# Last layer's scores from the normalised rows, norms centred during the power and finished by two engines, and fillers in layer 2's first two waits

## The diff under test

- Every norm centres the rows while GpSimd takes the power. After it VectorE scales the first half of the tiles and ScalarE the second; the two halves are evicted by ScalarE and VectorE (the first norm of the kernel keeps one evicting engine). The bias addition on GpSimd starts after the centring.
- The fillers of a norm are 6 instead of 10 (8 in the last layer's later norms, 6 instead of 13 in its first).
- The last layer projects no keys. While its first norm is computed, the key weights are transposed (`turn_keys`). The queries of four groups at a time are projected in one bank, multiplied by the turned key weights of each head (`own_absorbed`), and the scores are one full-precision product of that with `h_self`, the normalised rows. Queries and keys are no longer split there. The values of the first tile are projected ahead of the first scores, the others one step earlier than before.
- The copy of the weighted sums into `att` comes first in ScalarE's step instead of last (`keep_weighted`), in both wide layers. Of the output product's chunks, 2 are computed during the last tiles instead of 7 (layer 2) and 6 (layer 3), and the others behind the last tile.
- Layer 2 has 2 fillers ahead of its first projection, and 5 between its first projections and its first scores.

```diff
-WARM_NORM, WARM_OWN, WARM_FIRST, WARM_START, WARM_SPLIT, WARM_CROSS, WARM_MIXED = 10, 13, 4, 6, 4, 4, 4
+WARM_NORM, WARM_OWN, WARM_FIRST, WARM_START, WARM_SPLIT, WARM_CROSS, WARM_MIXED = 6, 6, 4, 6, 4, 4, 4
+WARM_LATE = 8
+WARM_PROJECTED, WARM_SCORED = 2, 5
...
+BATCH = GROUPS64 // 2
+QUERIES_AT, ABSORBED_AT = 4, 6
 TRANSPOSE_AFTER = 4
+CHUNKS_AHEAD = 2
...
+        self.values_ahead = 0 if self.nq > 1 else 1
+        self.values_at = range(2, 2 + NT) if self.nq > 1 else range(NT - 1)
+    def values_of(self, w):
+        return w - self.values_at[0] + self.values_ahead
...
+        k_turned = w2[:, 0:GROUPS64 * D].rearrange("p (c n) -> p c n", n=D)
+        q_own = w2[:, GROUPS64 * D:2 * GROUPS64 * D].rearrange("p (c n) -> p c n", n=P)
+        q_absorbed = w2[:, 2 * GROUPS64 * D:END2 - sum(weight_width(2, name) for name in FEED)].rearrange(
+            "p (b i q) -> p b i q", b=2, i=UNITS)
...
                 else:
-                    pool.wait_ge(ln_xhat, tiles_before(s, i) + norm_tiles(s, i))
+                    norm_wait(pool, ln_centred, s, i)
...
             def norm_rows(s, i):
-                norm_wait(dve, ln_rstd, s, i)
                 rows = stream(s, i) if i else x[:, :, :]
                 for t in range(norm_tiles(s, i)):
-                    ve.tensor_scalar(x_hat[:, t, :], rows[:, t, :], mv[:, t, 0:1], rstd[:, t:t + 1],
-                                     ALU.subtract, ALU.mult).then_inc(ln_xhat, 1)
-                mm.skip(norm_banks(s, i))
+                    last = ve.tensor_scalar(x_hat[:, t, :], rows[:, t, :], mv[:, t, 0:1], None, ALU.subtract)
+                last.then_inc(ln_centred, 1)
+                norm_wait(dve, ln_centred, s, i)
+                norm_wait(dve, ln_rstd, s, i)
+                for t in range(first_tiles(s, i)):
+                    ve.tensor_scalar(x_hat[:, t, :], x_hat[:, t, :], rstd[:, t:t + 1], None, ALU.mult).then_inc(ln_first, 1)
+                for half in range(norm_banks(s, i)):
+                    use = mm.take()
+                    if evicted_by_vector(s, i, half):
+                        use.filled(dve)
+                        ve.tensor_scalar((h_t if i else h_self)[:, 2 * P * half:2 * P * (half + 1)], use.ps[:, 0:2 * P],
+                                         vec[s][:, V_G + i:V_G + i + 1], vec[s][:, V_B + i:V_B + i + 1],
+                                         ALU.mult, ALU.add).then_inc(use.free, 1)
...
+            def turn_keys():
+                for half in range(2):
+                    use = mm.take()
+                    use.filled(act)
+                    sc.copy(k_turned[:, BATCH * half:BATCH * half + BATCH, :],
+                            use.ps[:, :].rearrange("p (c n) -> p c n", n=D)).then_inc(use.free, 1)
             def norm_columns(s, i):
                 if (s, i) in FOLD_BEFORE:
                     fold(*FOLD_BEFORE[s, i])
+                if (s, i) == (OWN, 0):
+                    turn_keys()
                 n = norm_tiles(s, i)
+                norm_wait(act, ln_centred, s, i)
+                norm_wait(act, ln_rstd, s, i)
+                for t in range(first_tiles(s, i), n):
+                    sc.activation(x_hat[:, t, :], x_hat[:, t, :], ACT.Identity, scale=rstd[:, t:t + 1]).then_inc(ln_last, 1)
                 for half in range(norm_banks(s, i)):
                     use = mm.take()
+                    if evicted_by_vector(s, i, half):
+                        continue
                     use.filled(act)
                     at = slice(2 * P * half, P * min(n, 2 * half + 2))
                     sc.activation((h_t if i else h_self)[:, at], use.ps[:, 0:at.stop - at.start], ACT.Identity,
...
+            def own_queries(batch):
+                use = mm.take()
+                use.filled(act)
+                sc.activation(q_own[:, BATCH * batch:BATCH * batch + BATCH, :], use.ps[:, :].rearrange("p (c q) -> p c q", q=P),
+                              ACT.Copy, scale=SCALE64).then_inc(use.free, 1)
+            def own_absorbed(batch):
+                use = mm.take()
+                use.filled(act)
+                sc.copy(q_absorbed[:, batch, 0, :], use.ps[:, :]).then_inc(use.free, 1)
+                mm.skip(1)
...
+            def keep_weighted(s, tiles, w):
+                done = w - tiles.finish_after
+                if done >= 0 and done % tiles.per_group == 0:
+                    g = done // tiles.per_group
+                    use = pv.take(counted=False)
+                    pv_step.wait(act, s, (g + 1) * tiles.per_group // tiles.half - 1)
+                    sc.copy(att[:, g, 0:tiles.columns], use.ps[:, 0:tiles.columns]).then_inc(use.free, 1)
...
-                wide_queries(s, 0)
-                wide_keys(s, 0)
+                if s == OWN:
+                    own_queries(0)
+                    wide_values(0, (0,))
+                    own_absorbed(0)
+                    wide_values(0, (1,))
+                else:
+                    wide_queries(s, 0)
+                    wide_keys(s, 0)
                 for w in range(tiles.count + tiles.finish_after):
+                    keep_weighted(s, tiles, w)
...
+            def turn_keys():
+                weights_here(OWN, "k1")
+                for half in range(2):
+                    use = mm.take()
+                    use.writable(pe)
+                    for c in range(BATCH):
+                        last = te.transpose(use.ps[:, P * c:P * c + P],
+                                            weight(OWN, "k1")[:, P * (BATCH * half + c):P * (BATCH * half + c) + P], ident)
+                    last.then_inc(use.full, 1)
+                    keys_turned.append(use)
...
                 uses, n = [], norm_tiles(s, i)
                 for half in range(norm_banks(s, i)):
                     use = mm.take()
                     use.writable(pe)
                     if half == 0:
-                        keep_warm(use.ps[:, :], {(0, 0): WARM_FIRST, (OWN, 0): WARM_OWN}.get((s, i), WARM_NORM))
+                        keep_warm(use.ps[:, :], {(0, 0): WARM_FIRST, (OWN, 0): WARM_OWN, (OWN, 1): WARM_LATE,
+                                                 (OWN, 2): WARM_LATE}.get((s, i), WARM_NORM))
                     for t in range(2 * half, min(n, 2 * half + 2)):
-                        pe.wait_ge(ln_xhat, tiles_before(s, i) + t + 1)
+                        rows_scaled(pe, s, i, t)
                         last = te.transpose(use.ps[:, P * (t % 2):P * (t % 2) + P], x_hat[:, t, :], ident)
                     last.then_inc(use.full, 1)
...
+            def own_queries(batch):
+                use = mm.take()
+                use.writable(pe)
+                for c in range(BATCH):
+                    g = BATCH * batch + c
+                    last = mul(use.ps[:, P * c:P * c + P], weight(OWN, "q1")[:, P * g:P * g + P], h_own[:, :])
+                last.then_inc(use.full, 1)
+                return use
...
+            def own_absorbed(batch, projected):
+                uses = [mm.take() for _ in range(UNITS)]
+                for use in uses:
+                    use.writable(pe)
+                projected.emptied(pe)
+                keys_turned[batch].emptied(pe)
+                for c in range(BATCH):
+                    g = BATCH * batch + c
+                    for i, rows in enumerate(HEAD_ROWS):
+                        last = mul(uses[i].ps[:, P * c:P * c + P], k_turned[rows, g, :], q_own[rows, g, :])
+                        if c + 1 == BATCH:
+                            last.then_inc(uses[i].full, 1)
+                absorbed.append(uses)
+            def own_scores(g, i):
+                if g % BATCH == 0:
+                    absorbed[g // BATCH][i].emptied(pe)
+                use = st.take()
+                use.writable(pe)
+                at = P * (g % BATCH)
+                mul(use.ps[:, :], q_absorbed[:, g // BATCH, i, at:at + P], h_self[:, :]).then_inc(use.full, 1)
...
             def wide_attention(s, normed):
                 tiles, first, transposed, weighted = WideTiles(s), first_tile(s), [], []
+                pv.idle(pe)
+                if s != OWN:
+                    keep_warm(lone_ps[1][:, :], WARM_PROJECTED)
                 for use in normed:
                     use.emptied(pe)
                 weights_here(s, "q1", "k1")
-                wide_queries(s, 0)
-                wide_keys(s, 0)
+                if s == OWN:
+                    projected = own_queries(0)
+                    wide_values(s, 0, (0,))
+                    own_absorbed(0, projected)
+                    wide_values(s, 0, (1,))
+                else:
+                    wide_queries(s, 0)
+                    wide_keys(s, 0)
+                    keep_warm(lone_ps[1][:, :], WARM_SCORED)
                 for w in range(tiles.count + tiles.finish_after):
...
-                        if g + 1 < GROUPS64:
-                            if w % tiles.per_group == tiles.queries_at:
-                                wide_queries(s, g + 1)
```

(140 more changed lines are left out.)

10 lines of the change are left out of this document (6 added, 4 removed).

## What the kernel has to compute

```python
def _ln(x, g, b):
    m = jnp.mean(x, axis=-1, keepdims=True)
    v = jnp.var(x, axis=-1, keepdims=True)
    return (x - m) * jax.lax.rsqrt(v + EPS) * g + b

def _attn(xq, xc, Wq, Wk, Wv, Wo, bo):
    q = (xq @ Wq).reshape(B, N, HEADS, D_HEAD)       # 16 heads of 64
    k = (xc @ Wk).reshape(B, S, HEADS, D_HEAD)
    v = (xc @ Wv).reshape(B, S, HEADS, D_HEAD)
    scores = jnp.einsum('bnhd,bshd->bhns', q, k) * scale
    attn = jax.nn.softmax(scores, axis=-1)
    return jnp.einsum('bhns,bshd->bnhd', attn, v).reshape(B, N, HEADS * D_HEAD) @ Wo + bo
...
x = _attn(_ln(x, g1, b1), _ln(x, g1, b1), Wq1, Wk1, Wv1, Wo1, bo1) + x
x = _attn(_ln(x, g2, b2), context, Wq2, Wk2, Wv2, Wo2, bo2) + x
x = _geglu_ff(_ln(x, g3, b3), Wp, bp, Wf, bf) + x
```

## The kernel as it stood

| what | value |
|---|---|
| median of 3 runs | 509.41 us (509.3 to 509.93) |
| time of the profiled execution | 508.82 us |
| its span on the slowest core (core 5) | 507.0 us |
| spans of the eight cores | 486.3 to 507.0 us |
| PE busy | 468.6 us (92%) |
| DVE, ACT, POOL busy | 308.6, 271.0, 188.7 us |
| the chain that ended last | PE 72%, DVE 15%, issue 6%, ACT 4% |

### Its profile

One profiled execution on the slowest core, in us unless ns is written; L12 is line 12 of the kernel. 1 busy time (PEld: TensorE's weight loads), 2 busy tenths in 40 slices (PEclk: granted clock), 3 DMA queues, 4 the chain that ended last, 5 costly groups with the idle time before them and its releaser, 6 DMA issues.

```text
span 507.0 us, 8074 instructions; the slowest of 8 cores (486.3 to 507.0 us)
## 1 busy us (share of the span) xinstructions
PE 468.6 (92%) x2889; PEld 278.0 (55%) x2889; DVE 308.6 (61%) x827; ACT 271.0 (53%) x507; POOL 188.7 (37%) x215
## 2 busy tenths in 40 slices
PE   3898889989999999999899999999999999899786
PEld 1343334546654444556556666666768475556654
DVE  7699885473366766372456777766741644658533
ACT  1146778344336775335577676677650343587413
POOL 5547799531300100121134655455640320134400
PEclk9899999999999999999988888888888899999999
DMA  5258310000230100040421011111000001000000
GB/s 127 97 158 221 85 63 0 3 0 1 62 123 4 43 1 1 18 150 1 155 74 41 20 24 43 43 41 43 1 1 1 0 26 59 1 1 1 1 0 6
DMA packets 13193, 22.10 MB, mean 44 GB/s; under 512 B 2786, under 2 KB 6114, under 8 KB 13154
## 3 DMA queue, kind: packets, MB, share of 16 engines
q1 hardware_dynamic: 13154, 21.58, 14.7%
HBM read 15.74 MB, written 2.16 MB: 35 GB/s over the span
## 4 chain that ended last, share of the span: by engine, by line
PE 72%; DVE 15%; issue 6%; ACT 4%; POOL 1%; DMA 1%; SPq 0%; DVEq 0%; ACTq 0%; POOLq 0%
PE pair L1381 42%; PE pv L1381 13%; PE pair L1706 8%; PE st L1381 4%; DVE m_row L911 3%; DVE att L915 2%; PE st L1551 2%; DVE k_hi L994 1%; PE pair L1412 1%; DVE probs L1048 1%; DVE c_max L1047 1%; DMA w<-in_w_q 1%; ACT probs_t L1213 1%; PE st L1600 1%; PE pair L1803 1%
## 5 line engine op out<-in xcount | busy, mean ns | idle before, releaser
L704 POOL TENSOR_TENSOR probs<-probs,r_wide 128x512 f32<-128x512 f32 x80 | 82.6, 1040 | 89.3 <-DVE r_wide L1027 88.6
L1381 PE MATMUL pair<-k_hi,q_stack 64*128 64x512 f32 (+4 forms) x182 | 62.5, 501 | 4.6 <-DVE k_hi L994 2.2
L1381 PE MATMUL pair<-zeros_bf,id_bf 128*128 128x512 bf16 x251 | 66.2, 389 | 0.4 <-ACT probs_t L1213 0.4
L1381 PE MATMUL pv<-probs_t,v 128*64 128x256 f32 (+3 forms) x576 | 59.0, 382 | 3.9 <-ACT att L1312 3.9
L674 POOL TENSOR_TENSOR rstd<-var_eps,power 128x4 f32<-128x4 f32 (+1 forms) x12 | 11.3, 944 | 129.6 <-DVE var_eps L846 129.6
L1706 PE MATMUL pair<-consts,probs 128*128 128x128 f32 x320 | 54.5, 302 | 0.0
L1023 DVE TENSOR_REDUCE m_wide<-pair 128x1 f32<-128x512 f32 x54 | 37.1, 687 | 25.6 <-PE pair L1381 25.1
L1706 PEld LDWEIGHTS pair<-consts,probs 128*128 128x128 f32 x320 | 42.2, 152 | 18.1 <-issue 10.2
L1299 ACT ACTIVATE probs<-pair,m_wide 128x512 f32<-128x512 f32 x54 | 37.3, 691 | 26.0 <-DVE m_wide L1023 25.3
L1381 PEld LDWEIGHTS pv<-probs_t,v 128*64 128x64 f32 (+1 forms) x576 | 30.9, 135 | 26.4 <-ACT att L1312 6.0
L1381 PEld LDWEIGHTS pair<-k_hi,q_stack 64*128 64x128 f32 (+1 forms) x182 | 23.6, 192 | 34.7 <-issue 24.7
(11 more groups left out here) (197 smaller groups left out, 901.6 us busy)
## 6 DMA issues: line engine op xcount, KB each, us to landing
stack_parts<-k_lo SPq DMA_DIRECT2D x16, 128.0 KB
w<-in_w_q SPq DMA_DIRECT2D x4, 512.0 KB, 4.9
w<-in_w_o SPq DMA_DIRECT2D x4, 512.0 KB, 8.1
q_stack<-q_stack SPq DMA_DIRECT2D x14, 128.0 KB, 2.4
k_lo<-k_lo SPq DMA_DIRECT2D x14, 128.0 KB, 2.3
w<-in_w_w SPq DMA_DIRECT2D x3, 512.0 KB, 7.7
w<-in_w_w SPq DMA_DIRECT2D x5, 256.0 KB, 6.9
q_stack<-stack_parts SPq DMA_DIRECT2D x8, 128.0 KB, 2.4
```

Of the source, the lines that this page charges most:

```text
L704: g.tensor_tensor(probs[:, k, :], probs[:, k, :], r_wide[:, k:k + 1].broadcast_to([P, T]), ALU.mult).then_inc(weights_scaled, 1)
L1381: return te.matmul(dst, lhs, rhs, start=start, stop=stop)
```

## Timing with the edit

New time over old: 0.9951, so close to no change.

| what | before | after |
|---|---|---|
| median | 509.12 us (6 runs, 507.72 to 509.93) | 506.39 us (6 runs, 504.63 to 506.63) |
| ratio after / before | | 0.9951, 95% interval 0.9932 to 0.997 |
| profiled execution | 508.82 us | 504.63 us (the lowest of the six) |
| span of its slowest core | 507.0 us (core 5) | 502.8 us (core 4) |
| span of its fastest core | 486.3 us (core 1, clock 1.000) | 481.8 us (core 3, clock 0.996) |

The time fell by 2.7 us, about half a per cent, where 10.5 us were forecast. 506.39 us lies outside the range of 493.0 to 503.5. A seventh run of the changed kernel took 526.63 us, with the cores of one die at mean clocks of 0.845 to 0.898, and is left out of the median as a slow one.

The account below looks back on a forecast made before the run. TensorE was taken to bound the kernel, with rows around a norm waiting for one four-engine chain. Norms 7, last attention 3 and later chunks and fillers 0.5 sum to 10.5 us, so 499.0 us, range 493.0 to 503.5.

Parts of the forecast that it names:

- The norms: Around nine four-tile norms on the path: hidden centring, halved scaling (about 0.5 us) and evictions (about 0.45) save 0.8 us each.
- a little contention: In the norms: all that GpSimd's bias addition was expected to cost, already allowed for in the 0.8 us a norm.
- The fillers: In nine norms: fillers of some 0.23 us shrink from 10 to 6, so TensorE gives the time back, 7 us.
- The last attention: In the last layer's attention: waiting goes while TensorE's work stays equal, which makes 3 us.
- fewer waits: In the last attention: waits for the first key split and late ones, such as 1.37 us for a copy, go; 3 us.
- cheaper scores: In the last attention: two full-precision products without key projections bring a group of two heads from 4.63 to near 4.0 us.
- folded queries: In the last attention: they come on top of the groups, in two batches of about 2.5 us.
- equal within 1 us: In the last attention: TensorE's work was to stay the same to within 1 us.
- new fillers: In layer 2: the added fillers fit into its waits and cost nothing.
- The clock: Rival in the last attention: denser work keeps 0.81, adding 11 to 12 us, time 511; slower in all was given 0.06.
- 482 us: Whole kernel: the time would be near this if the clock did not fall at all; held unlikely.
- behind it: After the last attention: later output chunks and shorter fillers in the last norms give 0.5 us.

## Looking back

### Why the prediction was wrong

**The main cause.** The change lets GpSimd's bias addition (1.26 us) start right behind the power, just before VectorE starts to scale the centred rows. VectorE is then held until the addition ends. Its two tiles take 1.40 or 1.41 us instead of 0.48 in seven of the eight norms from layer 0's second to layer 2's third, and 2.21 us in layer 1's first. With nothing changed but the addition's place, behind VectorE's scaling, the kernel took 496.19 us where the changed kernel took 505.29 and the kernel before 508.35, on the same chip. So the collision, with all that followed from it, costs 9.1 us, three times what the whole change brought there. Cores at full clock show the same: 486.3 us before, 481.8 with the change, 471.9 with the addition moved. Stage by stage, moving the addition took 0.80 to 0.96 us off each of the seven stages that begin with one such norm, close to the 0.93 us by which VectorE was held (1.41 less 0.48), and 3.02 us off the eighth, layer 1's attention, which the part on the fillers explains. In the last layer's first norm, where the addition comes later in both kernels, the stage did not change (49.76 and 49.79 us).

**The norms: forecast 0.8 us saved in each of nine, 7 us in all.** This is the step that failed. The prediction listed the savings rightly (centring behind the power, scaling and eviction by two engines), then booked the bias addition as "a little contention". The trace of the kernel before has the addition at 1.26 us and the diff has its new start; the two were not set side by side. Layer 2's first norm on core 1 of the kernel before:

```profile
243.84 1.02 POOL L674 TENSOR_TENSOR rstd<-var_eps,power 128x4 f32<-128x4 f32 x1 [9.35 <-DVE var_eps L846]
...
244.90 1.12 DVE L852 TENSOR_SCALAR x_hat<-x,mv,rstd 128x128 f32<-128x128 f32 x4 [1.13 <-POOL rstd L674]
...
246.09 1.26 POOL L684 TENSOR_TENSOR x<-x,bias 128x512 f32<-128x512 f32 x1 [1.23 <-DVE x_hat L852]
246.17 1.02 ACT L1145 ACTIVATE h_self<-pair,vec 128x256 f32<-128x256 f32 x2 [1.36 <-PE pair L1412]
```

From the power's start to the end of the last eviction it took 3.35 us before (243.84 to 247.19), 3.72 with the change (247.49 to 251.21), and 2.79 with the addition moved (240.54 to 243.33), each on a core at full clock. The six stages that begin with one such norm and hold no self attention grew by 0.00 to 0.96 us with the change, 2.6 us in all. With the addition moved five of them were 0.33 to 0.86 us shorter than before and one 0.05 us longer, 2.7 us shorter in all. The forecast of 7 us was thus too high even for a free VectorE. With the addition moved the kernel took 482.38 us, and with the norms done as before and the rest of the change kept 487.27, on one chip. So the new norms, with their 6 fillers, are worth 4.9 us there, about 0.5 us a norm. One part of the difference is that ScalarE's two tiles take 0.69 us where VectorE's take 0.48; the rest was not taken apart.

**The fillers: forecast that TensorE gives back the time of four.** It gave back none. With 10 fillers in the changed kernel TensorE still waited 0.33 us for the scaled rows of layer 2's first norm, and the stages were as long as with 6. What 6 did was to leave it idle longer. It is otherwise where the addition is moved: there TensorE waits only 0.26 us behind its 6 fillers, and four more of some 0.22 us would have lasted longer than that wait (an estimate from these rows). In layer 1's first norm two memsets of 0.94 and 0.95 us follow GpSimd's addition, and the second scaled tile waited for the first of them as well:

```profile
134.29 1.26 POOL L718 TENSOR_TENSOR x<-x,bias 128x512 f32<-128x512 f32 x1
...
134.43 2.21 DVE L891 TENSOR_SCALAR x_hat<-x_hat,rstd 128x128 f32<-128x128 f32 x2 [0.43 <-POOL rstd L708]
135.61 0.94 POOL L753 MEMSET q_stack<- 32x1024 f32 x1
...
135.69 0.33 PE L1530 MATMUL pair<-consts,x_hat 128*128 128x128 f32 x1 [1.16 <-DVE x_hat L891]
...
136.70 0.55 PE L1530 MATMUL pair<-consts,x_hat 128*128 128x128 f32 x3 [0.68 <-DVE x_hat L891]
```

TensorE stood idle for 1.16 and 0.68 us around the first transpose, and from about 137.3 us the granted clock was at half, 1.2 GHz, for 3.4 us, on an otherwise undisturbed core. It did not fall with 10 fillers, nor with the addition moved. That stage, layer 1's attention, grew by 2.04 us; with 10 fillers it was 1.27 us shorter again. These rows add up to the 3.02 us by which moving the addition shortened it: 0.93 us for the addition, 0.80 us for the memset (2.21 less 1.41), and 1.27 us. Which part of the idle time brings the clock down is not shown: in layer 1's second norm the same core's TensorE waited 1.95 us in one piece, and the clock stayed at 1.00.

**The last attention: forecast 3 us, found 8.65.** The rows bear out both mechanisms, fewer waits and cheaper scores, but the prediction let the cheaper scores be eaten up by the folded queries (the queries multiplied by the turned key weights) and was wrong there. Busy time of TensorE from the first norm's power to the second's fell from 52.44 to 47.72 us, where "equal within 1 us" was said: a group costs 3.77 us and not 4.0, and the two batches of folded queries cost about 2.0 us each and not 2.5 (eight pieces of queries took 0.97 us, sixteen of folding 1.09 us). Eight groups at 0.86 us less and two batches of 2.0 us make 2.9 us of the 4.7, an estimate; 0.6 us are fillers behind the first norm's power (2.9 us busy with fillers in the stage before, 2.3 after); the rest was not taken apart. TensorE's idle time fell from 5.97 to 2.04 us, 3.9 where 3 was forecast: the waits for the split keys are gone, and those for ScalarE's copy of the weighted sums fell from 3.7 to 0.9 us. With the norms done as before and the rest of the change kept, the stage was 50.93 us long at a mean clock of 0.98, so nearly all of this gain belongs to the attention. Layer 2's attention, for which no gain was forecast, was 1.05 us shorter in that run than before (130.19 against 131.24). So its new fillers, which the prediction called free, cost less than its other changes gave.

**The clock: forecast unchanged, with a lasting 0.81 in the last attention as the way to lose.** That did not happen: layer 3 ran at 1.00. The slowed stretch moved instead, from layer 2 to layer 1 and the first part of layer 2, and on the slowest core the clock was at half for 17 us in layer 1 (0.50 from 225.9 to 243.0 us, with TensorE busy for 16.7 us of it). Its price was a little higher. The slowest core's span was 20.7 us above a full-clock core's before (507.0 less 486.3) and 21.0 after (502.8 less 481.8), but the latter is the fastest of six executions; in the median of the six the slowest core spans 504.6 us, 22.8 above. So of the 4.5 us that a full-clock core gained (486.3 less 481.8) the clock took about 1.8. The 482 us that the prediction names for a clock that never falls does not follow from its own numbers: 499 less the 20.7 us is 478. The Trainium skill, page "TensorE: Matmul & The Clock Gate", Part 1, tells of a limiter that takes a whole die to 13/16 of the clock once three of its cores run dense matmuls. The level agrees with the 0.81 here. The reach does not, and the measurement decides: before, cores 2 and 3 were slowed (mean clocks of 0.941 and 0.940) while 0 and 1 of the same die stayed at 0.996 and 1.000. Why the stretch begins at 127 us in one execution and at 253 in another was not tried and stays open.

**The sum.** On a full-clock core: norms and the rest ahead of layer 3, forecast about -7, found +3.9; last attention, forecast -3, found -8.65; behind it, forecast about -0.5, found +0.3. That is -4.5 us, and -2.7 in the median of the slowest cores. These are two errors, of 11 us one way and 6 the other. With the addition moved the kernel came 12.2 us under the kernel before (496.19 against 508.35), not far from the 10.5 of the forecast, but that nearness would have been luck: the norms were still worth less than forecast and the last attention nearly three times as much.

### What to carry to other kernels

When a chain is shortened, look at what else its releaser sets free. An instruction that used to start behind the critical one may now start beside it. Here the critical one was VectorE's scaling in SBUF and the other GpSimd's addition in SBUF, and the scaling was held until the addition ended. Give the uncritical one a wait on the end of the critical work: here one changed semaphore was worth 9 us. Size fillers by the wait they stand in, after the wait has been measured; shortening them does not shorten a chain that they do not hold.

### What was not expected of the hardware

- GpSimd's 1.26 us addition held a VectorE scaling of 0.28 us to 1.21 us, until its own end: not a slower instruction but a blocked one. The Trainium skill, page "SBUF — State Buffer", section "SBUF: two separate sides", calls the port pair that the two engines share "an exclusive lock, not a bandwidth split". The trace agrees: 0.289 us at most with the addition elsewhere, 1.212 us beside it. A memset of GpSimd held the second tile too.
- Not every GpSimd instruction did so. The power on 128x4 elements ran for 1.02 us beside VectorE's centring and neither was longer for it: 1.02 us as in the kernel before, where VectorE waited for it, and 0.87 us for four tiles.
- The granted clock fell to half 0.6 us after the second of two TensorE idles of 1.16 and 0.68 us, and stayed there for 3.4 us. It did not fall behind a single idle of 1.95 us.
- Cores were slowed to 0.81 in pairs (2 and 3, 4 and 5) and not by die. On the slowest core the clock went further down to half while TensorE was busy for 16.7 of 17.1 us.
